# A mixture of experts with rows sorted by expert in DRAM through indirect transfers, in two halves of the tokens

## The diff under test

The tokens are taken in two halves of 8 pairs. In a first loop over all 16 pairs each token's hidden row is scattered twice to a table in DRAM, by indirect transfers that GpSimd issues, into the regions of the token's two experts; the position comes from a prefix sum over the tokens, made on TensorE and VectorE. The shared hidden rows are computed already turned, with the weights as the stationary side. After each half VectorE derives from the counts which expert and which first row belong to each of 39 slots of 128 rows (32 full ones and up to 7 more, as each expert's last slot may be partly filled), and SyncE fills up each region with zero rows. A second loop runs over 2 x 39 slots: it loads a slot's rows from an address read at run time, turns them, multiplies them by that slot's expert, whose number TensorE reads at run time, and stores the result. In the end each token's two result rows are gathered by indirect transfers, weighted and added, and the last norm follows. The first half's gathers and last norms stand between the slots of the second half (from slot 43 on, one step a slot, four slots a pair); those of the second half come after the last slot. Loops are unrolled. Each weight has its own semaphore.

In the diff `m` holds semaphores, `HALF` is 8 and `SL` is 39; removed lines are those of the functions above.

```diff
...
+    HALF = PAIRS // 2
+    HT = TILES // 2
...
+            def load_rows(s):
+                h = s // SL
+                if s % SL == 0:
+                    for n in range(4):
+                        sp.wait_ge(e["sc_out"][n], 32 * HT * (h + 1) // 4)
+                    sp.wait_ge(m["pad_out"], 16 * NE * (h + 1))
+                    if h == 0:
+                        sp.wait_ge(m["zero_out"], 32)
+                need(sp, "tb_mm", s - 3)
+                row = sp.value_load(table[0:1, h, 1, s % SL:s % SL + 1], min_val=0, max_val=2 * SORTED - P)
+                sp.dma_start(rows[:, s % 4], d["hid_s"][bass.ds(row, P), :]).then_inc(e["row_in"][s % 4], 16)
+            def store_rows(s):
+                h, at_ = s // SL, s % SL * P
+                sp.wait_ge(m["y_copy"], s + 1)
+                sp.dma_start(d[f"y_s{h}"][at_:at_ + P, :], yb[:, s % 3]).then_inc(e["y_out"][s % 3], 16)
...
+            for s in range(3):
+                load_rows(s)
+            for s in range(LAST):
+                if s == 2:
+                    pad(1)
+                if s + 3 < LAST:
+                    load_rows(s + 3)
+                if s >= 1:
...
+            def scatter(p):
+                pool.wait_ge(m["pos_done"], p + 1)
                 for z in range(2):
+                    t = 2 * p + z
+                    pool.wait_ge(m["mul_done"], 4 * p + 3 + z)
+                    for k in range(TOPK):
+                        pool.indirect_dma_start(d["hid_s"], bass.IndirectOffsetOnAxis(idx[:, t, k:k + 1], 0), hid[:, t % 4], None
+                                                ).then_inc(e["sc_out"][t % 4], 16)
+            def gather(c):
+                for z in range(2):
+                    t = 2 * c + z
+                    need(pool, "acc2", t - 3)
+                    for k in range(TOPK):
+                        pool.indirect_dma_start(g[:, t % 4, k], None, d[f"y_s{c // HALF}"], bass.IndirectOffsetOnAxis(gidx[:, t, k:k + 1], 0)
+                                                ).then_inc(e["g_in"][t % 4], 16)
...
+            for i, nxt in steps():
+                if nxt is not None:
+                    root(nxt)
+                if i is not None:
+                    scatter(i)
+            for h in range(2):
+                for n in range(3):
+                    pool.wait_ge(e["y_out"][n], 16 * (h + 1) * SL // 3)
+                pool.wait_ge(m["gidx_done"], h + 1)
+                for c in range(h * HALF, h * HALF + HALF):
+                    gather(c)
+                    if c > h * HALF:
+                        last_root(c - 1)
+                last_root(h * HALF + HALF - 1)
         @block.vector
...
+            def product(n):
+                i, q = n // 4, n % 4
+                dve.wait_ge(m["sil_done"], n + 1)
+                if q < 2:
+                    need(dve, "so_mm", i - 1)
+                    out = hidt[:, i % 2, 2 * q:2 * q + 2].rearrange("p c n -> p (c n)")
+                else:
+                    t = 2 * i + q - 2
+                    if t >= 4:
+                        dve.wait_ge(e["sc_out"][t % 4], 32 * (t // 4))
+                    out = hid[:, t % 4]
+                dve.tensor_tensor(out, sil[:, n % 2], ub[n % 2][:], ALU.mult).then_inc(m["mul_done"], 1)
+            def first_sum(p):
+                dve.wait_ge(e["a_in"][p % 2], 64 * (p // 2) + 64)
+                dve.wait_ge(m["wo_mm"], p + 1)
+                need(dve, "sq_done", 2 * (p - 1))
+                dve.tensor_tensor(flat(xs[:, p % 2]), flat(src[:, p % 2]), wop[:], ALU.add).then_inc(m["xs_done"], 1)
...
+            def logits_in(p):
+                dve.wait_ge(m["l_mm"], p + 1)
+                if p == 0:
...
+            def ranks(p):
                 dve.wait_ge(m["ex_done"], p + 1)
...
+                dve.tensor_scalar(mine[:], rank[:], float(TOPK), None, ALU.is_lt)
+                for k in range(TOPK):
+                    ins = dve.tensor_scalar(sel[:, 2 * p:2 * p + 2, k], rank[:], float(k), None, ALU.is_equal)
+                if p % HALF == 0:
+                    ins = dve.memset(cum[:, 0], 0.0)
+                else:
+                    ins = dve.tensor_copy(cum[:, 0], cum[:, 2])
+                link(ins)
+                link(dve.tensor_tensor(cum[:, 1], cum[:, 0], mine[:, 0], ALU.add))
+                dve.tensor_tensor(cum[:, 2], cum[:, 1], mine[:, 1], ALU.add).then_inc(m["m_done"], 1)
...
+            def places(p):
+                link(chosen(p, wsel[:, 2 * p:2 * p + 2], pe_[:]))
+                dve.wait_ge(m["pf_mm"], p + 1)
+                link(dve.tensor_tensor(posn[:], pf.rearrange("p (z n) -> p z n", z=2), off[:, p // HALF], ALU.add))
+                link(chosen(p, posf[:, 2 * p:2 * p + 2], posn[:]))
+                dve.tensor_copy(idx[:, 2 * p:2 * p + 2], posf[:, 2 * p:2 * p + 2]).then_inc(m["pos_done"], 1)
+            def first_acc(p):
+                dve.wait_ge(m["so_mm"], p + 1)
+                dve.tensor_tensor(acc[:, 2 * p:2 * p + 2].rearrange("p t n -> p (t n)"), flat(x[:, p % 2]), so[:], ALU.add).then_inc(m["acc0"], 1)
+            def tables(h):
+                dve.wait_ge(m["cn_mm"], h + 1)
...
+            def copy_out(s):
+                dve.wait_ge(m["ob_mm"], s + 1)
+                if s >= 3:
+                    dve.wait_ge(e["y_out"][s % 3], 16 * (s // 3))
+                dve.tensor_copy(yb[:, s % 3], ub[s % 2][:, 0:D]).then_inc(m["y_copy"], 1)
+            def gathered(c):
+                if c == 0:
+                    dve.wait_ge(m["acc0"], PAIRS)
+                for k, name in enumerate(("acc1", "acc2")):
                     for z in range(2):
+                        t = 2 * c + z
+                        if k == 0:
+                            dve.wait_ge(e["g_in"][t % 4], 32 * (t // 4) + 32)
+                        else:
+                            dve.wait_ge(m["acc1"], t + 1)
+                        dve.scalar_tensor_tensor(acc[:, t], g[:, t % 4, k], wsel[:, t, k:k + 1], acc[:, t], ALU.mult, ALU.add).then_inc(m[name], 1)
...
+            for i, nxt in steps():
+                if i is not None:
+                    product(4 * i)
+                    logits_in(i)
+                if nxt is not None:
+                    first_sum(nxt)
+                if i is not None:
+                    product(4 * i + 1)
+                if nxt is not None:
+                    variance(nxt)
+                if i is not None:
+                    ranks(i)
+                if nxt is not None:
+                    first_norm(nxt)
+                if i is not None:
+                    product(4 * i + 2)
+                    places(i)
+                    product(4 * i + 3)
+                    first_acc(i)
+                    if i % HALF == HALF - 1:
+                        tables(i // HALF)
+            for s in range(LAST):
+                copy_out(s)
+                if tail(s):
+                    c, k = tail(s)
+                    if k == 1:
+                        gathered(c)
+                    if k == 2:
+                        last_variance(c)
+                    if k == 3:
+                        last_norm(c)
+            for c in range(HALF, PAIRS):
+                gathered(c)
+                if c > HALF:
+                    last_norm(c - 1)
+                last_variance(c)
+            last_norm(PAIRS - 1)
...
+            def gate(n):
+                act.wait_ge(m["u_mm"], n + 1)
+                need(act, "mul_done", n - 1)
+                act.activation(sil[:, n % 2], ua[n % 2][:], ACT.Silu).then_inc(m["sil_done"], 1)
...
+            def copy_rows(s):
+                act.wait_ge(m["tb_mm"], s + 1)
+                need(act, "ob_mm", s - 1)
+                act.activation(rt[:, s % 2].rearrange("p k n -> p (k n)"), ua[s % 2][:], ACT.Copy).then_inc(m["rt_c"], 1)
...
+            def inner(n):
+                i, q = n // 4, n % 4
+                need(pe, "mul_done", n - 1)
+                if n in (0, 2):
+                    pe.wait_ge(m["wi0_in" if n == 0 else "wi1_in"], 16)
+                for side, bank in enumerate((ua[n % 2], ub[n % 2])):
+                    if q < 2:
+                        for c in range(2):
+                            at_ = side * HID + (2 * q + c) * P
+                            for k in range(KD):
+                                ins = pe.matmul(bank[:, c * 2 * P:(c + 1) * 2 * P], wi[0][:, k, at_:at_ + P],
+                                                xt[:, i % 2, k].rearrange("p z n -> p (z n)"), start=k == 0, stop=k == KD - 1)
+                    else:
+                        for k in range(KD):
+                            ins = pe.matmul(bank[:], xt[:, i % 2, k, q - 2], wi[1][:, k, side * HID:(side + 1) * HID], start=k == 0, stop=k == KD - 1)
+                ins.then_inc(m["u_mm"], 1)
+            def prefix(p):
+                pe.wait_ge(m["m_done"], p + 1)
+                pe.matmul(pf, upper[:], mine[:].rearrange("p z n -> p (z n)"), start=True, stop=False)
```

(232 more changed lines are left out.)

314 lines of the change are left out of this document (160 added, 154 removed).

## What the kernel has to compute

```python
x = _rmsnorm(src + sa, norm1_w)                    # sa: attention output @ Wo
flat = x.reshape(S, C)
shared = _swiglu(flat @ W_shared_in) @ W_shared_out
g_probs = jax.nn.softmax(flat @ Wg_gate + group_bias, -1)      # 2 groups of 4 experts
g_idx = jnp.argmax(g_probs, axis=-1)
e_logits = flat @ We_gate + expert_bias
in_group = e_group[None, :] == g_idx[:, None]
e_probs = jax.nn.softmax(jnp.where(in_group, e_logits, -jnp.inf), -1)
p_expert = e_probs * g_prob
topv, topi = jax.lax.top_k(p_expert, 2)
w = zeros((S, E)).at[arange(S)[:, None], topi].set(topv)
h = _swiglu(flat @ W1_shared)                      # one hidden row of 512 for all experts
routed = sum over e of h @ W2_experts[e] * w[:, e:e + 1]       # 8 experts, 512 -> 256
out = x + (shared + routed)
return _rmsnorm(out, norm2_w)                      # added to the layer's input
```

## The kernel as it stood

| what | value |
|---|---|
| time, median of 3 runs | 6172.91 us (6155.47 to 6177.64) |
| time of the profiled execution | 6178.81 us |
| its span | 6177.0 us |
| PE busy over the span | 5370.6 us (87%) |
| DVE / ACT / POOL busy | 3941.3 / 3130.6 / 2346.6 us |
| mean granted TensorE clock | 0.948 |
| PE busy, 5400 to 5600 us | 187.13 us |
| DVE / ACT / POOL busy, 5400 to 5600 us | 67.47 / 34.96 / 8.66 us |
| TensorE clock granted, 5400 to 5600 us | 0.95 |

### Profiler output for the unedited kernel

One profiled execution on the slowest core, in us unless ns is written; L12 is line 12 of the kernel. 1 busy time (PEld: TensorE's weight loads), 2 busy tenths in 40 slices (PEclk: granted clock), 3 DMA queues, 4 the chain that ended last, 5 costly groups with the idle time before them and its releaser, 6 DMA issues. The chain is left out here.

```text
span 6177.0 us, 139507 instructions
## 1 busy us (share of the span) xinstructions
PE 5370.6 (87%) x53888; PEld 3328.1 (54%) x53888; DVE 3941.3 (64%) x6854; ACT 3130.6 (51%) x4743; POOL 2346.6 (38%) x1998
## 2 busy tenths in 40 slices
PE   7788888888897798798888899978899997999998
PEld 3455555555685444577777788854233332444444
DVE  5899999999787555444444344456888884333333
ACT  5899999999456554222222233243366665111111
POOL 1787877788565333344444321144200000000000
PEclk9899999999998999799999999988899998999999
DMA  5102020200111243333233311045423222000000
GB/s 169 41 23 44 13 53 13 47 14 12 56 41 63 90 153 152 109 109 102 99 105 106 105 47 57 33 101 145 110 44 48 47 44 74 14 20 15 19 20 12
DMA packets 416040, 396.15 MB, mean 64 GB/s; under 512 B 231650, under 2 KB 370136, under 8 KB 407248
## 3 DMA queue, kind: packets, MB, share of 16 engines
q1 hardware_dynamic: 401616, 362.68, 21.2%
q10 hardware_dynamic: 13824, 25.17, 1.1%
HBM read 247.50 MB, written 140.23 MB: 63 GB/s over the span
## 5 line engine op out<-in xcount | busy, mean ns | idle before, releaser
L538 POOL TENSOR_SCALAR attn_u<-attn_rel,attn_aux 128x1024 f32<-128x1024 f32 x512 | 1091.0, 2131 | 272.2 <-DVE attn_nm L565 272.1
L689 PE MATMUL attn_tp<-attn_ident,attn_pr 128*128 128x128 f32 x4096 | 576.5, 285 | 238.6 <-ACT attn_pt L628 236.5
L3318 DVE TENSOR_REDUCE attn_mx<-attn_mp 128x1 f32<-128x512 f32 x1024 | 652.6, 685 | 91.6 <-PE attn_mp L3397 90.6
L689 PEld LDWEIGHTS attn_tp<-attn_ident,attn_pr 128*128 128x128 f32 x4096 | 453.0, 144 | 459.7 <-ACT attn_pt L628 320.1
L557 DVE SCALAR_TENSOR_TENSOR attn_u<-attn_rel,attn_aux,attn_u 128x1024 f32<-128x1024 f32 x512 | 681.6, 1331 | 28.0 <-POOL attn_u L538 19.6
L649 ACT ACTIVATE attn_pr<-attn_pr,attn_nm 128x1024 f32<-128x1024 f32 x512 | 605.9, 1183 | 89.0 <-DVE attn_nm L565 88.8
L3382 ACT ACTIVATE attn_pt<-attn_st 128x1024 f32<-128x1024 f32 x512 | 506.7, 1023 | 283.0 <-PE attn_st L3408 282.4
L565 DVE CUSTOM_DVE_ANT_0 attn_pr<-attn_u,attn_s 128x1024 f32<-128x1024 f32 x512 | 618.7, 1209 | 48.1 <-PE attn_s L680 32.8
L628 ACT ACTIVATE attn_pt<-attn_tp 128x512 f32<-128x512 f32 x1024 | 570.0, 628 | 11.3 <-PE attn_tp L689 11.1
L3774 PE MATMUL moe_ps<-moe_w,moe_hidt 128*128 128x512 f32 x1024 | 453.2, 593 | 0.0
L3397 PE MATMUL attn_mp<-attn_kt,attn_qt 96*128 96x512 bf16 x1024 | 371.7, 393 | 17.5 <-DMA attn_qt<-s_q 16.5
(11 more groups left out here) (492 smaller groups left out, 10223.4 us busy)
## 6 DMA issues: line engine op xcount, KB each, us to landing
s_qkv<-gin_qkv SPq DMA_DIRECT2D x32, 1536.0 KB, 5.1
core_qk<-s_qkv SPq DMA_DIRECT2D x32, 1024.0 KB, 5.1
attn_qt<-s_q SPq DMA_DIRECT2D x384, 64.0 KB, 2.9
attn_kt<-s_k SPq DMA_DIRECT2D x192, 128.0 KB, 4.4
core_arow<-s_alr SPq DMA_DIRECT2D x32, 512.0 KB, 3.7
core_grow<-s_gar SPq DMA_DIRECT2D x32, 512.0 KB, 3.7
core_vv<-s_qkv SPq DMA_DIRECT2D x32, 512.0 KB, 3.6
s_o<-core_o ACTq DMA_DIRECT2D x32, 512.0 KB, 2.8
```

What stands on the lines that cost most here:

```text
L538: pool.tensor_scalar(u[:, x % 4], rel[:, z % 2, 1], aux[:, s, 4 + NH + h:5 + NH + h], aux[:, s, 4 + 2 * NH + h:5 + 2 * NH + h], ALU.mult, ...
L689: ins = pe.transpose(tp[k][:, n], pr[:, x % BUF, (4 * k + n) * P:(4 * k + n + 1) * P], ident[:])
L3318: dve.reduce_max(mx[w % 2][:].rearrange("p h t a -> p (h t a)")[:, j:j + 1], bank(("row", number))[:], AX.X).then_inc(m["max_done"], 1)
```

## A guess before measuring

TensorE was taken to bound the changing stage, 925 us. After the change, pairs 272, slots 195 and exposed gathers with norms 60 us sum to 527 us, about 400 us less: 5773 us, range 5660 to 5890.

## Measured

Faster: a run takes 4.8% less time than it did.

| | before | after |
|---|---|---|
| time, median | 6174.65 us | 5872.27 us |
| range | 6155.47 to 6177.64 (4 runs) | 5869.11 to 5883.11 (4 runs) |
| ratio, 95% interval | | 0.952, 0.9497 to 0.9543 |
| time of the profiled execution | 6178.81 us | 5883.11 us |
| its span | 6177.0 us | 5881.3 us |

The kernel is 302 us faster, where 400 were forecast; the time lies inside the forecast's range of 5660 to 5890 us, near its slow end. The traces give the same difference for the last stage alone, 963.8 - 662.9 = 300.9 us.

The account below looks back on a forecast made before the run.

Parts of the forecast that it names:

- the price of the first loop: First loop over 16 token pairs: 17 us a pair, an estimate, 272 us in all, with the scatters hidden behind it.
- the other two parts: The 78 slots, forecast at 195 us, and the exposed second-half gathers with the last norms, forecast at 60 us.
- The allowance for hand-overs: First loop: 4.6 us of the 17 us a pair, for TensorE and VectorE handing over to each other several times.
- The slots: Second loop, 78 slots: 1.6 us of transposes and products, taken as 2.5 us a slot with the register read, 195 us.
- the allowance of 0.9 us for reading the expert's number into a register: Each slot of the second loop: TensorE's register read, for which no row had a price, within 2.5 us a slot.
- The end: After the last slot: 32 second-half gathers issued one after another by GpSimd, bounded at 93 us, taken as 60 with last norms.
- The forecast's way to be slower: Last stage: every indirect transfer occupies GpSimd for 6.6 us, stage 942 us, 6190 us in all; slower given chance 0.03.

## Looking back

### Why the kernel became 302 us faster, and not 400

**What the gain is.** TensorE bound the old stage, and it multiplied each token by eight experts: 1024 recorded products of 512 columns, 453 us. Sorting the rows leaves 624 of 256 columns, 151.5 us, which is 302 us less. That this is the cause was shown from both sides: the old kernel with only a quarter of each expert product, and everything else as it was, took 5867 us, 0.9518 of the kernel before, where the changed kernel took 0.952 of it; and the changed kernel with its expert products made four times over took 6241 us in its one run, more than the kernel before. Beside that old kernel with a quarter of the products, whose stage took 665.2 us against 662.9, the rest of the change cancels out. That it does so almost to the microsecond is chance: gains and losses of tens of us stand against each other. The entry is 19 us shorter (19.8 instead of 38.8 us to the first SwGLU product): the first tokens are no longer loaded behind all the weights. TensorE is busy 93% of the time in the pairs, where it was busy 83% (523.6 of 630 us) in the quartered loop. Against this stand the filling of 78 slots where 64 full ones would hold the rows, last gathers and norms of 63.8 us in which TensorE has no work, and a hole of 9 us at the start of the slots.

**The step that failed: the price of the first loop.** It was forecast at 17 us a pair, 272 us, and took 23.4 us from one pair to the next, 380.7 us in all: 109 us more, which is the whole miss (the 19 us of the entry, not counted, went the other way, and the other two parts were 4 us over each). That the time of 5872 us still fell inside the forecast's range, which ends at 5890 us, is in part luck: without the uncounted 19 us of the entry it would have been about 5891. The forecast's sum took 36 products of 256 and 512 columns a pair at the time of one record in the trace, 10.4 us. But each float32 product of the program is two records. It could have been seen ahead: the group with the shared output counted 256 records where the program makes 16 x 2 x 4 = 128 products, and the group with the expert weights 1024 where it makes 512. The groups of these products after the change are 348.4 us of TensorE time over 16 pairs, 21.8 us a pair, twice the 10.4 counted. The Trainium skill's page "FP8 and Floating Point Precision", section "TensorE Precision Notes", says that true float32 takes four passes through the array; the trace shows two instructions for a product, each of 512 columns taking 0.43 us, and does not show how they divide inside.

**The allowance for hand-overs hid a part of this.** Beside 12.4 us of TensorE work, of which the 10.4 are a part, the forecast allowed 4.6 us a pair for the hand-overs between TensorE and VectorE. In the kernel as it is TensorE stands idle only 1.7 us of a pair's 23.4 (26.6 of 375 us), so its work was some 9.4 us above the count, and the allowance, 2.9 us too large, took a part of that back. For the work that had been counted the allowance would have been too small: when half of these products were left out, which takes 9.5 us of TensorE work from a pair, a pair still took 19.8 us, not 17. TensorE then waited 5.5 us a pair for VectorE's ranks, where it waits 1.6 us in the kernel as it is, and the granted clock of the stretch fell from 0.96 to 0.83; of the 9.5 us only 3.6 came off the time.

**The slots were right by two errors that cancel.** They were forecast at 2.5 us each, 195 us, and took 198.6 us. The products were counted at half here too (1.0 us, in fact 1.73), and the allowance of 0.9 us for reading the expert's number into a register was not needed: in the first half TensorE goes from the four turns (0.43 us) to the eight records (1.73 us) without a gap, 2.17 us a slot. The difference went into the hole of 9 us at the start of the slots, where SyncE's eight zero fills kept the row loads back (with the fills spread over later slots TensorE was busy 23.03 instead of 14.59 us of the 25 us around the hole, and the stage went from 662.9 to 654.3 us), and into the second half's slots, 90.5 us for some 35 of them (417 recorded products, 12 a slot), 2.6 us each, where ScalarE and VectorE make the first half's last norms in between. The waits of the changed kernel from 5730 to 5810 us (us in all, times, longest) show it:

```profile
ACT moe_junk L3933 <- DVE moe_acc L3838: 26.4, 8, 3.4
...
PE moe_ub L4062 <- ACT moe_rt L3927: 8.8, 14, 0.7
```

ScalarE stands in its order at the squares of the gathered rows until VectorE has added them, and the rows that it should copy for TensorE come late. This is read from the trace alone; no run moved the norms.

**The end was right in size, not in its working.** The 32 gathers were forecast with the last norms at 60 us and took 63.8 us, with no TensorE work at all. The 60 was chosen below 93 us, 32 times the landing time of a plain 64 KB load; a gather moves 128 KB, and it is not their landing one by one that fills the time. The timeline shows them issued one close behind another by GpSimd:

```profile
5817.46 0.42 DVE L3826 COPY moe_yb<-moe_ub 128x256 f32<-128x256 f32 x1 [1.30 <-PE moe_ub L4062]
...
5820.46 1.01 POOL L3659 DMA_INDIRECT moe_g<-s_y_s,moe_gidx  x1 [10.74 <-issue]
5821.78 0.96 POOL L3659 DMA_INDIRECT moe_g<-s_y_s,moe_gidx  x1 [0.30 <-issue]
...
5867.02 0.95 POOL L3659 DMA_INDIRECT moe_g<-s_y_s,moe_gidx  x1 [0.30 <-issue]
```

The first starts 3 us behind the last slot's copy, and from there to the end of the last they take 47.5 us: most hold GpSimd for about 0.96 us, with 0.30 us before the next, and between them GpSimd makes the inverse roots of six norms (4.7 us). The last pair's landing, sums, norm and store take the remaining 13.3 us. The forecast's way to be slower supposed that each of the 128 indirect transfers holds GpSimd for 6.6 us. No row stood behind that price; about 6.5 us is what it takes in the forecast's own numbers to lose the whole gain, (925 - 97) / 128. It was far off: the scatters took 0.98 us each and hid behind the first loop.

### What to carry to other kernels

Before a row's mean is used as the price of a program's instruction, divide the row's count by what the program makes: where one product is two records, every term built on it is half of what it will cost. A change that takes work off the bounding engine is worth the time of that work, and it can be tested cheaply in the old kernel by leaving the work out; here that gave the changed kernel's ratio, 0.9518 against 0.952, without any of the sorting, though so close only because the other gains and losses of the change happened to cancel. What remains around the removed work should then be priced by its slowest chain, not only by the engine that was the bound, because the second engine may stand just behind it: here, with 9.5 us less work for TensorE in a pair, only 3.6 us came off.

### What the runs showed of the hardware

An indirect transfer of 128 rows, each with an address of its own, held GpSimd for about 1 us (mean of 64 scatters of 2 KB rows 0.98 us, of 64 gathers of 1 KB rows 0.99 us), with 0.30 us between two. The Trainium skill's page "DMA: Bandwidth & Descriptors", section "Latency and other measured facts", puts the first byte of a transfer issued by GpSimd at about 1 us, for the work of emitting it. GpSimd is held here for about as long; no trace here shows the first byte itself.

Reading a number from the table into a register of TensorE cost no visible time in a slot (2.17 us are 0.43 for the four turns and 1.73 for the eight records), while a fill at an address read at run time took SyncE 1.0 us (eight in 8.0 us).

TensorE had no work from 5630.3 to 5639.1 us, 8.83 us. Behind that its granted clock was 0.50 from 5639 to 5644.5 us, the 1.2 GHz level, and 1.00, the 2.4 GHz level, from 5645 to 5650 us (busy us of PE, PEld, DVE, ACT and POOL, then the granted clock):

```profile
5639.00:5644.50 5.50, 5.20 (x15) 3.98 (x16) 0.27 (x1) 0.60 (x1) 0.00 (x0) 0.50 0.70 192
5645.00:5650.00 5.00, 5.00 (x29) 4.41 (x28) 0.85 (x2) 1.68 (x3) 0.00 (x0) 1.00 0.49 142
```

The eight records of the slot at the lower level took 3.78 instead of 1.73 us.
